# The shared expert of eight batches moved into the attention stage, with an early table for sixteen routed tiles

### Which function is being tuned?

```python
x = layernorm(x + attn(x))                 # 16 heads of 8; Q, K, V, O circulant
# second attention, encoder_hc = x, decoder_hq = ctx (16, 120, 128)
Sim = (x @ w_1)[:, :, None] + (ctx @ w_2)[:, None, :] + einsum('bid,bjd->bij', x * w_3, ctx) + b_sim
hq_hat = softmax(Sim, axis=2) @ ctx
Batt = softmax(max(Sim, axis=2), axis=1)
hc_bar = einsum('bi,bid->bd', Batt, x)
x = layernorm(x + concat([x, hq_hat, x * hq_hat, x * hc_bar]) @ W_qv + b_qv)
# experts, I = 256; swiglu takes even and odd columns of 2 * I = 512
def swiglu(x):
    g, l = minimum(x[..., ::2], 7.0), clip(x[..., 1::2], -7.0, 7.0)
    return g * sigmoid(1.702 * g) * (l + 1.0)
scores = softmax(x @ gate_w.T)
_, idx = top_k(scores + gate_b, 2)         # comb: the scores of the two chosen
for e in range(8):
    routed += comb[:, e, None] * (swiglu((x @ w1[e] + b1[e]) * (x @ w3[e] + b3[e])) @ w2[e] + b2[e])
shared = swiglu((x @ sw1 + sb1) * (x @ sw3 + sb3)) @ sw2 + sb2
out = layernorm(x + routed + shared)
```

### What was edited?

- The shared expert of the first eight batches (two groups of four) is computed in the attention stage, one step in every second slot from slot 25 on, nine steps a group: eight products with 128 hidden columns of W1 or W3 as the stationary operand and the 512 transposed tokens of the group moving, then one step of down products. Biases are added by ScalarE and VectorE per partition. The tile stage has 47 tiles in place of 55.
- The table of tiles is built in two parts: 16 full tiles from the first twelve batches (at slots 66 and 67), 23 more once all are routed. The routing of the last group is spread over tiles 6 to 13.
- The second bank of `pT` goes to the shared steps; `PT` has three buffers in place of four; weighted values are issued for two slots at a time.
- The negated row maximum becomes column 0 of `A`, so that one transpose carries both; several narrow operands (`max_parts`, `batt`, `batt_inv`) are padded with zeros to 128 partitions or columns.
- Weight loads move to other slots, and semaphores are merged.

```diff
-NA = 16
+SG = 2
+NA = B - G4 * SG
 NR = (2 * B * P + E * (P - 1)) // P
-NT = NR + B
+NE = (2 * (NG - 1) * G4 * P - E * (P - 1)) // P
...
-ROUTE = 7
+SHARED_SLOT, SHARED_SLOTS = 25, 18
+PAD_LOAD = 9
+LAST_ROUTING = {6: (0,), 7: (1, 2), 8: (3, 4), 9: (5,), 10: (6, 7), 11: (8,)}
+LAST_COUNT, LAST_TILES, LAST_TABLE = 10, 12, 13
...
+HALVE_SLOTS = {14: E, **{36 + e: e for e in range(E)}}
+UP_SLOTS = {**{15 + 4 * e: e for e in range(E - 2)}, 62: E - 2, 63: E - 1}
+DOWN_SLOTS = {13 + 4 * k: (2 * k, 2 * k + 1) for k in range(E // 2)}
 ROUTE_SLOT = 25
 SCATTER_SLOT = ROUTE_SLOT + ROUTE_STEPS
 FFN_SLOT = 67
+EARLY_TILES = ROUTE_SLOT + G4 * U * (NG - 2) + ROUTE_STEPS - 1
 
...
-        max_parts = sb("max_parts", [P, 2, H], F32R)
+        max_pad = sb("max_pad", [P, P], F32R)
+        max_parts = max_pad[:, 0:2 * H].rearrange("p (k h) -> p k h", k=2)
...
-        neg_rowmax = sb("neg_rowmax", [P, 2])
         Aexp = sb("Aexp", [P, 2, NC])
         Asum = sb("Asum", [P, 2])
         Ainv = sb("Ainv", [P, 2])
-        A = sb("A", [P, 2, NC])
-        AT = sb("AT", [NC, 2, P])
+        A = sb("A", [P, 2, NC1])
+        AT = sb("AT", [NC1, 2, P])
         top = sb("top", [1, 2])
-        batt = sb("batt", [1, 2, P])
+        batt = sb("batt", [P, 2, P])
         batt_sum = sb("batt_sum", [1, 2])
-        batt_inv = sb("batt_inv", [1, 2])
+        batt_inv = sb("batt_inv", [P, 2])
         batt_col = sb("batt_col", [P, 2])
         hqT = sb("hqT", [P, 2, P])
...
+        hidT = [hid[:].rearrange("p k n -> p (k n)"), W1[:, (E - 2) * I2:(E - 1) * I2]]
+        b1_col, b3_col = sb("b1_col", [P, 2, 2]), sb("b3_col", [P, 2, 2])
+        x2_of = [W[:, (E - 1) * I2:E * I2] for W in (W1, W3)]
+        lin_g, lin_l = XH[:].rearrange("p k n -> p (k n)")[:, 0:G4 * P], PT[:, 3, :]
...
+        def shared_use(n):
+
+            g, i = divmod(n - SHARED_SLOT, SHARED_SLOTS)
+            return (g, i // 2) if 0 <= g < SG and i % 2 == 0 else None
+
+        def x2T(b):
+            return x2_of[b // G4][:, qcols(b)] if b < G4 * SG else X2T[:, b % 2, :]
+
...
 
-            sp.wait_ge(pad_sb, 1)
-            for e in range(E):
-                row = sp.value_load(pad_start[0:1, e:e + 1], min_val=0, max_val=DUMMY - P)
-                sp.dma_start(xs.ap()[bass.ds(row, P), :], pad_row[:]).then_inc(s_pad, 16)
-
-            sp.wait_ge(s_scat, 16 * 2 * B)
+            sp.wait_ge(s_scat, 16 * 2 * G4 * (NG - 1))
+            sp.wait_ge(tab_sb, 1)
+            for r in range(NE):
+                load(r)
+                if r == PAD_LOAD:
+                    sp.wait_ge(pad_sb, 1)
+                    for e in range(E):
+                        row = sp.value_load(pad_start[0:1, e:e + 1], min_val=0, max_val=DUMMY - P)
+                        sp.dma_start(xs.ap()[bass.ds(row, P), :], pad_row[:]).then_inc(s_pad, 16)
+
+            sp.wait_ge(s_scat_last, 16 * 2 * G4)
             sp.wait_ge(s_pad, 16 * (E + 1))
-            sp.wait_ge(tab_sb, 1)
-            for r in range(NR):
+            sp.wait_ge(tab_sb, 2)
+            for r in range(NE, NR):
                 load(r)
...
+            def add_shared(g):
+                if g < SG:
+                    pool.wait_ge(f_out, 9 * (g + 1))
+                else:
+                    pool.wait_ge(y_sb, G4 * (g - SG + 1))
+                pool.tensor_tensor(Z[:, g * G4:(g + 1) * G4, :], Z[:, g * G4:(g + 1) * G4, :], X2[:, g * G4:(g + 1) * G4, 0:D],
+                                   ALU.add).then_inc(f1_sb, 1)
...
+                if i in (1, 3):
+                    for k in range(G4):
+                        scatter(NG - 1, (i // 2) * G4 + k)
...
                 act.wait_ge(sT_ps, u + 1)
-                if u >= 4:
-                    act.wait_ge(pv_ps, u - 3)
-                act.activation(PT[:, u % 4, :], pT[:, u % 2, :], ACT.Exp, scale=SCALE).then_inc(p_sb, 1)
+                if u >= 3:
+                    act.wait_ge(pv_ps, u - 2)
+                act.activation(PT[:, u % 3, :], pT[:, 0, :], ACT.Exp, scale=SCALE).then_inc(p_sb, 1)
...
-                    act.activation(batt[:, p, :], pX[0:1, p, P:2 * P], ACT.Exp, bias=top[:, p:p + 1], scale=-1.0,
+                    if b == 0:
+                        act.wait_ge(c_pad, 3)
+                    act.activation(batt[0:1, p, :], pX[0:1, p, 0:P], ACT.Exp, bias=top[:, p:p + 1], scale=-1.0,
                                    accum_out=batt_sum[:, p:p + 1]).then_inc(be_sb, 1)
-                    act.copy(AT[:, p, :], pX[0:NC, p, 0:P]).then_inc(aT_sb, 1)
+                    act.copy(AT[:, p, :], pX[0:NC1, p, 0:P]).then_inc(aT_sb, 1)
...
+            def shared_up(g, i):
+
+                c, step = i // 4, i % 4
+                done = 9 * g + i
+                if i == 8:
+                    act.wait_ge(f_ps, done + 1)
+                    act.copy(Z[:, g * G4:(g + 1) * G4, :].rearrange("p b d -> p (b d)"), pT[:, 1, :]).then_inc(f_out, 1)
+                elif step == 0:
+                    if g == 0 and c == 0:
+                        act.wait_ge(s_bcol, 32)
+                    else:
+                        act.wait_ge(f_hid, 2 * g + c)
+                    act.wait_ge(f_ps, done + 1)
+                    act.activation(lin_g, pT[:, 1, :], ACT.Identity, bias=b1_col[:, c, 0:1], scale=1.0).then_inc(f_out, 1)
+                elif step == 2:
+                    act.wait_ge(f_g, 2 * g + c + 1)
+                    if g:
+                        act.wait_ge(f_ps, 9 * g)
+                    act.activation(hidT[c], lin_g, ACT.Tanh, scale=ALPHA / 2).then_inc(f_th, 1)
+                    act.wait_ge(f_ps, done + 1)
+                    act.activation(lin_l, pT[:, 1, :], ACT.Identity, bias=b1_col[:, c, 1:2], scale=1.0).then_inc(f_out, 1)
...
+            def shared_products(g, i):
+
+                c, step = i // 4, i % 4
+                done = 9 * g + i
+                if i < 8 and step == 1:
+                    if g == 0 and c == 0:
+                        dve.wait_ge(s_bcol, 32)
+                    dve.wait_ge(f_ps, done + 1)
+                    dve.wait_ge(f_out, done)
+                    dve.scalar_tensor_tensor(out=lin_g, in0=pT[:, 1, :], scalar=b3_col[:, c, 0:1], in1=lin_g, op0=ALU.add,
+                                             op1=ALU.mult).then_inc(f_out, 1)
+                    dve.wait_ge(f_out, done + 1)
+                    dve.tensor_scalar(lin_g, lin_g, LIMIT, None, ALU.min).then_inc(f_g, 1)
+                elif i < 8 and step == 3:
+                    dve.wait_ge(f_ps, done + 1)
+                    dve.wait_ge(f_out, done)
+                    dve.scalar_tensor_tensor(out=lin_l, in0=pT[:, 1, :], scalar=b3_col[:, c, 1:2], in1=lin_l, op0=ALU.add,
+                                             op1=ALU.mult).then_inc(f_out, 1)
+                    dve.wait_ge(f_th, 2 * g + c + 1)
+                    dve.scalar_tensor_tensor(out=lin_g, in0=hidT[c], scalar=1.0, in1=lin_g, op0=ALU.add,
+                                             op1=ALU.mult).then_inc(f_lin, 1)
+                    dve.wait_ge(f_out, done + 1)
+                    dve.tensor_scalar(lin_l, lin_l, LIMIT, -LIMIT, ALU.min, ALU.max).then_inc(f_lin, 1)
+                    dve.wait_ge(f_lin, 2 * (2 * g + c + 1))
+                    dve.scalar_tensor_tensor(out=hidT[c], in0=lin_l, scalar=1.0, in1=lin_g, op0=ALU.add,
+                                             op1=ALU.mult).then_inc(f_hid, 1)
...
+                if shared_use(n - 1):
+                    shared_products(*shared_use(n - 1))
+                if n == EARLY_TILES:
+                    early_tiles()
+                if n == EARLY_TILES + 1:
+                    tile_table(0, NE)
                 if n >= FFN_SLOT + 1:
                     tile(n - FFN_SLOT - 1, (n - FFN_SLOT - 1) % 2)
             for m in range(LAST_SLOT - FFN_SLOT + 1, NT + 1):
 
-                for k in {ROUTE: range(1), ROUTE + 1: range(1, COUNT_STEP), ROUTE + 2: range(COUNT_STEP, ROUTE_STEPS)}.get(m, ()):
+                for k in LAST_ROUTING.get(m, ()):
                     routing(NG - 1, k)
-                if m == ROUTE + 2:
-                    padding_rows()
-                if m == ROUTE + 3:
-                    expert_tiles()
-                if m == ROUTE + 4:
-                    tile_table()
+                    if k == COUNT_STEP + 1:
+                        padding_rows()
+                if m == LAST_TILES:
+                    late_tiles()
+                if m == LAST_TABLE:
+                    tile_table(NE, NR - NE)
                 tile(m - 1, (m - 1) % 2)
             sum_choices(0)
...
-                    pe.wait_ge(p_sb, u - 1)
-                pe.matmul(pT[:, u % 2, :], Kst[:, (b // 2) % 2, j, (b % 2) * P:(b % 2 + 1) * P],
+                if u >= 1:
+                    pe.wait_ge(p_sb, u)
+                pe.matmul(pT[:, 0, :], Kst[:, (b // 2) % 2, j, (b % 2) * P:(b % 2 + 1) * P],
                           Qdiag[:, b % 2, j, :, :], start=True, stop=True).then_inc(sT_ps, 1)
 
...
```

(97 more changed lines are left out.)

120 lines of the change are left out of this document (64 added, 56 removed).

### What did one profiled run look like?

The page is one execution under the profiler, slowest core; times in us unless marked ns, Lnnn a source line. Parts: engine busy times, 40 slices in busy tenths (PEclk is TensorE's granted clock), DMA queues, the critical chain, the costliest instruction groups (busy, mean ns, idle before and its releaser), DMA issues.

```text
span 454.9 us, 8566 instructions
## 1 busy us (share of the span) xinstructions
PE 355.4 (78%) x2422; PEld 217.9 (48%) x2437; DVE 286.7 (63%) x837; ACT 183.0 (40%) x516; POOL 191.0 (42%) x373
## 2 busy tenths in 40 slices
PE   2625697888886878878877997789999999999500
PEld 1213355555554555555555653355555565556300
DVE  3433356577877668865563668966666666666353
ACT  1211233344343433333332453255555555555313
POOL 9400014333331664345424332631666566556424
PEclk9999979899999999997696999999999999999855
DMA  4752724474637474311000000211111111111063
GB/s 103 186 166 90 199 64 118 155 227 137 184 96 216 137 187 107 107 49 43 15 1 12 14 23 25 70 29 33 41 48 41 43 49 46 43 41 30 23 186 92
DMA packets 52653, 39.56 MB, mean 87 GB/s; under 512 B 7079, under 2 KB 46088, under 8 KB 52603
## 3 DMA queue, kind: packets, MB, share of 16 engines
q1 hardware_dynamic: 50337, 34.33, 27.6%
q0 software_dynamic: 2272, 4.69, 3.1%
HBM read 26.05 MB, written 12.69 MB: 85 GB/s over the span
## 4 chain that ended last, share of the span: by engine, by line
PE 55%; DVE 15%; issue 8%; SPq 8%; DMA 6%; POOL 3%; ACT 3%; another core or an unknown queue 0%; ACTq 0%; POOLq 0%; DVEq 0%
PE pT L1302 9%; PE pS L1302 9%; PE pM L1313 5%; PE pO L1293 3%; PE pO L1175 3%; PE pM L1138 2%; PE pS L1303 2%; PE pT L1162 2%; PE pO L1179 2%; SPq L352 2%; DMA Qdiag<-maxT 2%; PE pT L1303 2%; DMA X<-in_x 2%; DVE negmax L826 1%; PE pX L1246 1%
## 5 line engine op out<-in xcount | busy, mean ns | idle before, releaser
L634 POOL DMA_INDIRECT ys<-sim_rhs,row_dest x39 | 41.2, 1055 | 53.5 <-ACT sim_rhs L760 53.5
L1302 PE MATMUL pT<-W,XH 128*128 (+1 forms) x110 | 59.1, 619 | 0.1
L1302 PE MATMUL pS<-W,XH 128*128 (+1 forms) x110 | 57.2, 602 | 0.0
L926 DVE TENSOR_TENSOR PT<-pT,PT 128x512 f32<-128x512 f32 x55 | 37.9, 690 | 29.0 <-PE pT L1303 16.4
L686 ACT ACTIVATE PT<-pT 128x512 f32<-128x512 f32 x64 | 38.0, 594 | 41.6 <-PE pT L1162 38.7
L826 DVE TENSOR_REDUCE negmax<-pS 128x4 f32<-128x512 f32 x64 | 43.4, 679 | 10.7 <-PE pS L1152 10.4
L744 ACT COPY XH<-pO 128x384 f32<-128x384 f32 x55 | 26.4, 479 | 55.7 <-PE pO L1295 50.5
L1313 PEld LDWEIGHTS pM<-W,XH 128*128 128x128 f32 x220 | 33.4, 193 | 20.7 <-issue 15.0
L536 POOL TENSOR_SCALAR vareps<-meanvar 128x1 f32<-128x1 f32 x32 | 7.1, 223 | 84.8 <-DVE meanvar L853 84.7
L1152 PE MATMUL pS<-Kdiag,Qst 128*128 128x512 f32 x64 | 36.8, 578 | 6.6 <-DMA Qst<-parts_scr 6.2
L1162 PE MATMUL pT<-Qdiag,Kst 128*128 128x512 f32 x64 | 31.3, 489 | 9.4 <-DMA Qdiag<-maxT 9.2
(11 more groups left out here) (211 smaller groups left out, 757.0 us busy)
## 6 DMA issues: line engine op xcount, KB each, us to landing
parts_scr<-qk_hi SPq DMA_DIRECT2D x16, 256.0 KB, 3.1
W<-in_L_ffn_w SPq DMA_DIRECT2D x16, 256.0 KB, 3.2
Kdiag<-parts_scr SPq DMA_DIRECT2D x64, 48.0 KB
Qst<-parts_scr SPq DMA_DIRECT2D x32, 96.0 KB
Kst<-parts_scr SPq DMA_DIRECT2D x32, 96.0 KB
Qdiag<-parts_scr SPq DMA_DIRECT2D x64, 48.0 KB
sim_add<-xs SPq DMA_DIRECT2D x39, 65.0 KB
parts_scr<-qk_lo SPq DMA_DIRECT2D x8, 256.0 KB, 3.3
```

The source lines that it names most:

```text
L634: pool.indirect_dma_start(ys.ap(), bass.IndirectOffsetOnAxis(ap=row_dest[:, k:k + 1], axis=0), YO[:, i % RING, :], None).then_inc(s_ysc[i ...
L926: dve.tensor_tensor(prod[:, p, :], pT[:, p, :], up1[:, p, :], ALU.mult).then_inc(prod_sb, 1)
L1302: pe.matmul(bank, XH[:, 1 - p, 2 * P:3 * P], W[:, bass.ds(e_up * I2, I2)], start=True, stop=False)
```

### How fast was the old version?

| | before |
|---|---|
| time, median of 3 (lowest, highest) | 454.44 us (449.22, 454.82) |
| the profiled execution: time, span | 456.69 us, 454.9 us |
| TensorE busy, share | 355.4 us, 78% |
| VectorE busy, share | 286.7 us, 63% |
| ScalarE busy, share | 183.0 us, 40% |
| GpSimd busy, share | 191.0 us, 42% |
| mean granted clock of TensorE | 0.929 of full |

### What was expected?

The prediction took TensorE to set the pace in both stages. Tiles -25 us, attention +11 and the change of stages +3.5 summed to -10.5 us, so 444 us, range 434 to 453 us.

### Faster or slower?

Change in run time: -3.7%.

The changed kernel takes 435.25 us (median, 432.68 to 437.21) against 452.06 us before, a ratio of 0.9625 with a 95% interval of 0.9532 to 0.9718. On a second chip it took 434.39 us against 451.66, ratio 0.9606 (0.9523 to 0.9690). That is about 17 us less. A ratio leaves out executions over 1.5% above the fastest of their kernel, so it can differ a little from that of the two medians.

What follows compares the result with a forecast made beforehand.

Steps and rivals of the forecast that it cites:

- Tile stage: In the tile stage, eight of 55 tiles removed at about 3.1 us each, coming off whole: -25 us.
- The seam: At the change from attention to tiles, small VectorE operations (+1.5 us) and a wait for the third group (+2 us).
- The early table: At the change of stages, some twenty dependent small VectorE operations would add 1.5 us.
- the first routed tile: Eight tiles after the start, it comes about when the third group's scatters and its load land: +2 us.
- Attention: In the attention stage, +14.5 us of TensorE work, 5 us credited for idle spots, 2 us for VectorE: net +11 us.
- the transposing product and the paired and padded ones: In attention, dropping the row maximum's product saves 6 us; paired weighted values and padded operands may give 2 to 3 more.
- 5 us of idle time: In attention, TensorE's idle spots wait for the batches' chain, which a product at the slot's end shortens: 5 us credited.
- TensorE's term: In attention, 16 shared products at 1.0 us and 3.5 us for each group's down products: +23 us of TensorE.
- VectorE's term: In attention, VectorE gains about 14 us of work and is nearly as full, which gives 2 us back.
- The failed step: In both stages TensorE sets the pace, so time put into attention is only partly hidden.

### Why the direction was right and the size too small

**The outcome and its cause.** The kernel went from 452.06 to 435.25 us. The tile stage, from its first product to the end of the kernel, lost 26.9 us (209.5 to 182.6 us). The attention stage gave back about 10 us in the median runs (2.9 us in the pair of traces, where the one before was long), and 8 to 10 us of that go when VectorE's work on the shared expert's hidden layer is taken away: with those operations of VectorE and ScalarE made 8 columns wide and every product kept, the kernel took 424.43 us against 434.39 for the changed kernel on the same chip; with VectorE's alone, 427.27 us at the same ratio to the kernel before (0.9433 both, the changed kernel 0.9606 beside them). With TensorE's shared products made 8 columns wide in their place, it took 435.33 us, no gain. With no shared work in the attention stage at all it took 425.90 us. How VectorE's work costs that time is shown in part only (below).

**Tile stage, forecast -25 us: right.** Eight tiles at 3.1 us are 24.8 us. The other 2 us are TensorE's idle time between the first and the last product of the tiles, which fell from 11.3 to 9.2 us. TensorE is busy for 40.00 us of a 40 us window there, so what is taken away comes off whole.

**The seam, forecast +3.5 us: too dear.** The early table cost nothing that can be seen (13.0 and 12.6 us between the last attention scores and the first tile product), and the first routed tile waited 1.3 us for its load, where +1.5 and +2 us were put down.

**Attention, forecast +11 us: nearly the right sum by luck, from wrong terms.** The prediction let TensorE set the pace. It charged TensorE 23 us for the shared products, took 8.5 us off for the transposing product and the paired and padded ones, credited 5 us of idle time, and put down 2 us for VectorE (together 11.5). Two of these terms were mis-sized and offset each other.

TensorE's term was too large even as TensorE's own time: from the start of each shared product to the start of the next product it is 15.4 us (9.1 us for the sixteen wide products, 0.57 each where 1.0 was taken, a figure read from durations of instructions that overlap, and 6.3 us for the down products). As run time it came to nothing, and so did the economies. With pairing (weighted values issued for two slots at a time), padding of narrow operands and the shared transpose of the row maximum undone, TensorE was busy 7.8 us longer in 48 slots of attention (numbers 12 to 59 of 64, all the shared work among them), and the kernel took 436.38 us, a ratio of 0.9626 against 0.9625. Taking most of the columns of the shared products away gained nothing.

VectorE's term was four to five times too small: 10.2 us of its busy time removed shortened the kernel by 8 to 10 us, though VectorE is busy for only 117.54 of the 151.62 us of these slots. The failed step is the one that took the fuller engine for the one whose added work costs run time.

**How VectorE's work costs time.** With VectorE's operations thin the 48 slots are 8.7 us shorter (142.88 in place of 151.62 us), and 7.5 us of that lie in nine of them, the same nine in both traces of the changed kernel. Two things stand in these places. One is a wait of TensorE on VectorE: in one slot VectorE has four operations on the hidden layer ahead of the score maximum, TensorE waits 1.5 us for the maximum, and the slot takes 4.79 in place of 2.88 us; in another TensorE waits 1.7 us for the last of the four before the down products, and the slot takes 5.11 in place of 3.12 us. The other is the clock: three slots at a granted clock of 0.72 take 12.35 us, and 9.88 us at 1.00 with VectorE thin; over the 48 slots 20.5 us are at half clock, and 3.4 with VectorE thin. TensorE's idle time fell by 2.8 us in all, and its busy time by 6.0 us for the same products. 31 of the 48 slots are equal within 0.1 us, and in the other eight longer and shorter ones cancel but for 1.2 us. So the price is not a slower pace in every slot. It comes where VectorE's queue is late for something that TensorE needs next, and with work at half clock.

Whether the lower clock is a cause or comes with the waits is open. The clock alone does not make the difference, as far as whole executions tell: the changed kernel took 430.24 and 434.02 us at mean clocks of 0.897 and 0.910, and the kernel with VectorE and ScalarE thin 428.11 and 423.94 us at 0.904 and 0.908.

**Where TensorE's savings went.** Into waits, and into the clock. Pairing and padding took 7.8 us of busy time out of 48 slots and 5.2 of them came back as idle time (24.3 us in place of 19.1); the work that was left ran at a granted clock of 0.93 in place of 0.97, one profile of each. With no shared work at all the clock was 0.84 (in the execution with the lowest mean clock of four, 0.868 against 0.903 to 0.911), with the thin products (8 columns wide) 0.81; with full products and a thin VectorE 0.99. In the trace this is why the thin products gained nothing: about 10 us of work were taken out of the stretch, and the rest of TensorE's work took 123.4 us in place of 112.0, with 58 us at half clock in place of 20.5. The Trainium skill, in TensorE: Matmul & The Clock Gate, section "Part 1: The HAM clock gate", has the clock follow TensorE's activity, between 1.2 and 2.4 GHz; by that rule less work on TensorE can mean slower work. The traces agree, as far as they set the kernels with less TensorE work (0.81 and 0.84) against the changed one (0.93). Its section "Terms" puts the loss at the time at the low rate times one half. The traces show less. Beside the shared products, by the starts of the instructions, TensorE's work took 108.5 us with 3.4 us of the stretch at half clock (VectorE thin), 112.0 us with 20.5 (the changed kernel), 121.6 us with 47.8 (no shared work) and 123.4 us with 58.0 (thin products), so 0.2 to 0.3 us for each us at half clock.

**The range.** 434 to 453 us held the result at its lower edge. The sum was too high by 9 us: 2 us in the tile stage, 3.5 us at the seam, 1 us in attention, and 2.4 us because it started from 454.44 us, where the kernel before has 452.06 us beside the changed one. The growth of attention is uncertain by some 4 us itself, as the interval of the ratio (0.9532 to 0.9718) is.

**What is open.** No run removed one of these waits alone (by issuing the down products some slots later, for instance), and none held the clock. So it is not shown how the 8 to 10 us divide between them. Nor is it shown what the pairing alone is worth: it measured 433.54 us undone against 435.25, inside the intervals.

### What carries over to other kernels?

Do not take the engine with the highest busy share for the one on which added work is paid: here TensorE was busy for 84% of the stretch and VectorE for 78%, and taking the added work off TensorE gained nothing while taking it off VectorE gained 8 to 10 us. The waits before the change gave a hint and no more: of 23 us that TensorE waited in these 48 slots, 9.0 us ended on VectorE. A test by engine is cheap: keep the waits, and make one engine's operands a few columns wide. Then compare the two traces slot by slot, for the price may sit in a few places. And an economy on TensorE can be given back by its own granted clock, so look at the clock of the stretch before a saving is booked.

### What did the runs show of the hardware?

- With thin shared products the granted clock of the 48 slots was 0.81, against 0.93 in the changed kernel, though TensorE idled as long (24.8 and 24.3 us) and its longest waits were near alike (3.0 and 2.5 us). Over the whole kernel the four executions had 0.850 to 0.889, the eight of the changed kernel 0.883 to 0.930. At the lower clock the small products of the weighted values took more time (lines of the group view, thin products, then the changed kernel):

```profile
L1314 PE MATMUL pO<-PT,Vz 128*32 128x128 f32 x384 | 24.0, 329 | 0.0
```

```profile
L1314 PE MATMUL pO<-PT,Vz 128*32 128x128 f32 x384 | 21.0, 293 | 0.0
```

- Issuing the products that use 32 columns of the array in pairs of slots saves the passage to whole-array products once in two slots. From the first product with `head_ones` of a slot to the next other product it is 0.39 us a slot before and 0.33 us after, these products themselves included; after the change it is 0.25 us where another 32-column product follows and 0.41 us where a whole-array one does. The Trainium skill, in TensorEngine Tiling (Array Packing), section "Key Properties", says that a change of tiling mode drains the engine; the trace agrees in direction.
- A `scalar_tensor_tensor` on 128x512 float32 took 682 to 750 ns and one on 128x8 154 to 220 ns, so some 0.2 us of each are left at 8 columns.
